# A two-layer attention and SwiGLU block: the values matmuls of a group issued in two halves

**Trace summary.** The page is one execution under the profiler, slowest core; times in us unless marked ns, Lnnn a source line. Parts: engine busy times, 40 slices in busy tenths (PEclk is TensorE's granted clock), DMA queues, the critical chain, the costliest instruction groups (busy, mean ns, idle before and its releaser), DMA issues.

```text
span 1033.1 us, 15910 instructions
## 1 busy us (share of the span) xinstructions
PE 853.4 (83%) x4993; PEld 275.7 (27%) x4993; DVE 808.8 (78%) x897; ACT 678.8 (66%) x1251; POOL 198.0 (19%) x155
## 2 busy tenths in 40 slices
PE   2899988888888888888888888888889987477494
PEld 2444432222221221222122122212222213244253
DVE  6555669999897987989798799979994208898977
ACT  2644338878786786777678678777787776254360
POOL 5267610000000000000000000000000006474844
PEclk9999969999998998999899999989999698697788
DMA  5152131112211112221112212112011101010001
GB/s 148 36 101 64 41 70 21 40 21 57 67 30 42 42 39 58 34 61 30 42 42 58 53 23 58 30 41 71 21 42 43 42 1 53 11 31 10 10 21 31
DMA packets 33731, 44.85 MB, mean 43 GB/s; under 512 B 8340, under 2 KB 23204, under 8 KB 32136
## 3 DMA queue, kind: packets, MB, share of 16 engines
q1 hardware_dynamic: 30408, 42.49, 17.7%
q10 hardware_dynamic: 2784, 1.58, 0.6%
q0 software_dynamic: 480, 0.14, 0.1%
HBM read 26.10 MB, written 13.63 MB: 38 GB/s over the span
## 4 chain that ended last, share of the span: by engine, by line
PE 48%; ACT 19%; DVE 18%; issue 12%; DMA 1%; ACTq 1%; SPq 0%; DVEq 0%
PE ps L1150 25%; ACT probs L731 16%; PE ps L1137 10%; DVE arena L943 5%; PE ps L1018 4%; DVE negmax L843 4%; PE ps L1108 3%; PE ps L1035 3%; DVE qa L927 1%; DVE arena L953 1%; ACTq L730 1%; DMA xres<-_attn_hidden_states_dram 1%; PE ps L999 1%; DVE arena L935 1%; ACT ctx_raw L719 1%
## 5 line engine op out<-in xcount | busy, mean ns | idle before, releaser
L843 DVE TENSOR_REDUCE negmax<-ps 128x1 f32<-128x1024 f32 x512 | 604.3, 1219 | 124.3 <-PE ps L1108 121.8
L731 ACT ACTIVATE probs<-ps 128x512 f32<-128x512 f32 x1024 | 533.3, 604 | 162.2 <-PE ps L1137 157.3
L1137 PE MATMUL ps<-qb,kb 50*128 50x512 bf16 x1024 | 321.0, 394 | 51.6 <-ACT probs L731 49.4
L1108 PE MATMUL ps<-ka,qa 48*128 48x512 bf16 x1024 | 332.6, 393 | 10.3 <-DVE nm_parts L856 7.3
L1150 PE MATMUL ps<-probs,v_st 128*32 128x512 f32 x2048 | 283.4, 626 | 29.9 <-ACT probs L731 9.8
L1137 PEld LDWEIGHTS ps<-qb,kb 50*128 50x128 bf16 x1024 | 78.1, 95 | 377.3 <-ACT probs L731 328.9
L607 POOL TENSOR_TENSOR xnT<-xnT 64x1024 f32<-64x1024 f32 x8 | 19.7, 2467 | 640.7 <-DMA xnT<-r_scr 640.7
L1018 PE MATMUL ps<-xnT,wT 128*128 128x512 f32 x192 | 95.4, 625 | 14.7 <-ACT arena L662 12.4
L587 POOL TENSOR_TENSOR arena<-arena 128x512 f32<-128x512 f32 x48 | 69.5, 1454 | 152.8 <-ACT arena L664 151.8
L1108 PEld LDWEIGHTS ps<-ka,qa 48*128 48x128 bf16 x1024 | 76.1, 94 | 81.7 <-DVE negmax L843 61.6
L1150 PEld LDWEIGHTS ps<-probs,v_st 128*32 128x32 f32 x2048 | 41.0, 109 | 112.1 <-ACT probs L731 97.8
(11 more groups left out here) (109 smaller groups left out, 464.9 us busy)
## 6 DMA issues: line engine op xcount, KB each, us to landing
qa<-q_near SPq DMA_DIRECT2D x16, 256.0 KB, 4.1
qb<-q_near SPq DMA_DIRECT2D x16, 256.0 KB, 4.3
v_st<-arena SPq DMA_DIRECT2D x16, 256.0 KB, 4.0
c_scr<-ctx_raw SPq DMA_DIRECT2D x16, 256.0 KB, 2.1
xres<-_attn_hidden_states_dram SPq DMA_DIRECT2D x8, 256.0 KB, 6.5
q_near<-arena SPq DMA_DIRECT2D x32, 64.0 KB
q_far<-arena SPq DMA_DIRECT2D x32, 64.0 KB
qa<-q_far SPq DMA_DIRECT2D x16, 128.0 KB, 4.1
```

The lines of the kernel that those rows point to most:

```text
L731: nc.scalar.activation(probs[:, g % 2, k, :], ps[:, b_bank(g, k), :], ACT.Exp).then_inc(exp_done, 1)
L843: nc.vector.tensor_reduce(negmax[:, par, h, tt:tt + 1], ps[:, slot:slot + 2, :], AX.XY, ALU.max, negate=True).then_inc(max_taken, 1)
L1108: mm = nc.tensor.matmul(ps[:, 2 * (pos % 2) + half, :], qa[rows, par, h, tt * P:(tt + 1) * P], ka[rows, par, half * CH:(half + 1) * CH], s ...
L1137: nc.tensor.matmul(ps[:, b_bank(g, k), :], kb[rows, par, kt * P:(kt + 1) * P], qb[rows, par, 4 * slot + k, :], start=True, stop=True).then ...
```

**Starting point.**

| what | value |
|---|---|
| median of three runs | 1037.39 us |
| profiled execution, its own time | 1035.08 us |
| its span | 1033.1 us |
| PE busy, of the span | 853.4 us (83%) |
| DVE busy | 808.8 us (78%) |
| ACT busy | 678.8 us (66%) |
| values matmuls (L1150), busy, records | 283.4 us, 2048 |
| second-pass scores (L1137), busy, records | 321.0 us, 1024 |
| first-pass scores (L1108), busy, records | 332.6 us, 1024 |
| exponentials (L731), busy, mean of one | 533.3 us, 604 ns |
| maxima (L843), busy, mean of one | 604.3 us, 1219 ns |
| mean granted clock of TensorE | 0.937 of full |

**Task.**

```python
q = (hidden_states @ Wq.T + bq) * SCALING
k = hidden_states @ Wk.T
v = hidden_states @ Wv.T + bv
q = q.reshape(bsz, tgt_len, NUM_HEADS, HEAD_DIM)
scores = jnp.einsum('bthd,bsd->bhts', q, k)
probs = jax.nn.softmax(scores, axis=-1)
ctx = jnp.einsum('bhts,bsd->bthd', probs, v)
ctx = ctx.reshape(bsz, tgt_len, EMBED_DIM)
return ctx @ Wo.T + bo
```

**Modification.**

`pv` takes a half: it multiplies 256 of the 512 columns of each of its four matmuls. The first half of group g - 1 is issued where the whole was, behind the second score pair of group g, the second half behind the fourth. The semaphore `pv_done` is raised by the second half. The start flag stands on the first half of a unit's first group, the stop flag on the second half of its last. The second pass has three banks, as before.

```diff
-            def pv(i, g):
+            def pv(i, g, half):
...
+                cols = slice(half * CH // 2, (half + 1) * CH // 2)
                 pe.wait_ge(exp_done, 4 * n + 4)
                 if u_g == 0:
                     wait(pe, ctx_taken, 2 * i + par)
                 for q in range(4):
-                    last = nc.tensor.matmul(ps[32 * q:32 * q + 32, 7, :], v_st[:, par, kt, slot, :],
-                                            probs[:, g % 2, q, :], start=(u_g == 0), stop=(u_g == GROUPS - 1))
-                last.then_inc(pv_done, 1)
+                    last = nc.tensor.matmul(ps[32 * q:32 * q + 32, 7, cols], v_st[:, par, kt, slot, :],
+                                            probs[:, g % 2, q, cols], start=(u_g == 0 and half == 0),
+                                            stop=(u_g == GROUPS - 1 and half == 1), skip_group_check=True)
+                if half == 1:
+                    last.then_inc(pv_done, 1)
...
-                    if g > 0:
-                        pv(i, g - 1)
-                    elif not is_first(i):
-                        pv(i - 1, 2 * GROUPS - 1)
+                    before = (i, g - 1) if g > 0 else None if is_first(i) else (i - 1, 2 * GROUPS - 1)
+                    if before:
+                        pv(*before, 0)
...
                             a_half(a + 1, (x + 1) % (2 * A_STEPS), i + 1, k)
+                    if before:
+                        pv(*before, 1)
...
-            pv(PAIRS - 1, 2 * GROUPS - 1)
+            for half in range(2):
+                pv(PAIRS - 1, 2 * GROUPS - 1, half)
```

**After the run.** The kernel now needs 2.9% less time.

The changed kernel took 1009.17 us in the median of four runs (1002.79 to 1022.19), against 1037.22 us before. The ratio is 0.971, with a 95% interval from 0.9625 to 0.9795: faster by 2.9%. The slowest of the four, whose clock fell furthest, counts in the median and not in the ratio. The profiled execution took 1002.79 us (span 1000.8 us, mean granted clock 0.915 against 0.937). The four runs spread far more than those of before, and with the clock: 1002.79 and 1003.26 us at 0.915 and 0.916, 1015.09 us at 0.903, 1022.19 us at 0.892. Only the first of them has a trace, so where in the kernel the others lost their time is not shown.

A forecast was written before the change was run, and what follows sets the result against it. It took a circle through the last exponential and the values matmuls as the bound, with VectorE near its limit; savings of 33 and 6 us less 3 us given back took 1037.4 to about 1001 us, range 980 to 1045 us.

The forecast's parts named there:

- a circle through the last exponential and the whole values group: Layer 0 attention: last exponential releases values matmuls (1.07 us), then third score matmul (0.33 us); groups stand 2.56 us apart.
- 0.4 us of hand-over and two exponentials: Last part of the group's circle, after the score matmul of the next group's third exponential (0.33 us).
- A half takes 0.6 us of TensorE where the whole took 1.0: Values matmuls on PE: estimated 0.6 us for a half against 1.0 us, since fill and hand-over come twice.
- four score pairs of 0.21 us: PE's score work in a group: with two halves it makes 2.05 us of PE, below the 2.56 us period.
- VectorE's floor of 2.36 us: Groups with maxima: the circle shrinks some 0.4 us to 2.15, below VectorE's about 2.36 us, so VectorE sets the pace.
- a pace of 2.42 us: Expected period of groups with maxima, since PE, waiting in order on two engines, won't feed VectorE without gaps.
- 0.14 us a group: Saving in each of the 234 groups with maxima, 33 us in all.
- The 22 groups without maxima save 0.3 us each, 6 us: Groups without maxima: perhaps 0.3 us saved each, 6 us in all, down towards ScalarE's 2.06 us.
- 3 us given back at unit changes: Loss at the unit changes, 3 us, set against the savings of 33 and 6 us.
- The way to a slower kernel: Eight half-column records nearly as long as whole ones: PE needs 2.75 us a group, 1086 us; slower had chance 0.22.

**Why the prediction was right, and where its steps were not.**

The main cause of the measured gain: half of the values work was moved out of a closed circle of waits, into time in which TensorE had waited for ScalarE (49.4 us of idle time before the second-pass scores, at most 2.8 us after). Before, one dependence closed the circle of a group: the last exponential, the whole values group of 1.07 us, the third score matmul, two exponentials, 2.56 us in all. With the second half behind the fourth score pair a quiet group, that is one away from the changes of units and pairs, took 2.21 to 2.26 us. Two runs show that it is the place: with both halves issued at the old place a quiet group took 2.56 us again and the kernel 1055.87 us; with the whole group moved behind the fourth pair a quiet group took 2.39 us and the kernel 1015.18 us. The last 0.18 us need the halves: with the whole group in one piece behind the fourth pair, the first score matmul, its exponential, the fourth score matmul, which needs the bank that this exponential empties, and the whole values group make a new circle of 2.39 us. A half ahead of the third pair is done during that exponential.

Point by point:

- **What bounds the kernel: a circle through the last exponential and the whole values group.** Right. It was gone as soon as values work was moved behind the fourth pair, in both runs that moved it. One reading in it was wrong, without a consequence: "0.4 us of hand-over and two exponentials" counts a part twice. The two exponentials start 0.49 us apart and take 1.09 us together, and under 0.1 us is left for hand-over.
- **A half takes 0.6 us of TensorE where the whole took 1.0, and with four score pairs of 0.21 us that is 2.05 us.** Nearly right for halves that stand apart: 0.57 us each, so 1.14 us against 1.0. Back to back they cost nothing: sixteen records took 1.07 us, as eight did. The score pairs were priced too low: the one behind each half took 0.32 us, so TensorE needed 2.21 us a group and not 2.05.
- **VectorE's floor of 2.36 us and a pace of 2.42 us.** This step failed. The 2.35 us were two maxima with the start after an idle time in them; fed without a gap, five took 5.74 us and stood 1.13 us apart, so the floor is 2.26 us. It is reached only late in a unit; in most quiet groups TensorE's own 2.21 us set the pace. The term "0.14 us a group" was 0.30 to 0.35 us: 53.9 us from 161 quiet groups, where I had 33 us for 234.
- **The 22 groups without maxima save 0.3 us each, 6 us.** They saved 2.6 us. Only the last quiet ones run at 2.21 us; the others among them hold the projections and transposes.
- **3 us given back at unit changes.** This was mis-sized most, and it is why two errors met in a right total. The five places where TensorE's loop over the pairs jumps back gave back 15.8 us, and the 14 places where the maxima are turned round for the second pass 10.1 us, while the unit changes themselves took no longer than before. At such a turn TensorE needs the two parts of the maxima from VectorE, and the values group that stood ahead of this is only half as long there. That it covered the wait fits the sums: with the whole group gone from that place the turns took 95.2 us, against 90.9 with a half there and 80.8 with the whole. At two of the 14 the clock fell as well (0.66 granted from 462 to 467 us, 0.59 from 548 to 552), and the two groups took 1.5 us more than at the turns alike, which makes 3 us of the 10.1.
- **The way to a slower kernel, that eight short records take as long as eight long ones.** It did not come: 0.57 us against 1.00. What came instead I had not named, a cost of the longer program.

That cost was shown from both sides. The halves make one pass of the loop 1745 records long on TensorE, against 1231, and loads of program code, 16 KB each, none from 320 to 740 us before, now came 43 times. At each of the five jumps TensorE stood still twice, for 2.30 to 3.07 us, beginning within 0.5 us of the begin of a load, and went on at the lower clock (0.52 granted from 476 to 483 us). With both halves at the old place, where they gain nothing, the jump places took 92.9 us against 76.4. With TensorE's loop written out the five jump places took 73.0 us and not 92.2, and the kernel 994.01 us; the same writing out of the kernel before changed nothing (1036.5 us against 1035.71). The Trainium skill, "Runtime: NRT & Kernel Launch", section "Instruction fetch mechanics", says that TensorE's program memory holds 128 KiB and is refilled in blocks of 16 KiB, and that a jump to what isn't held has to wait for a load. The loads of 16 KB and the standstills agree. The same section speaks of two blocks that are held; here a pass of 1231 records was repeated with no load from 320 to 740 us, more than two blocks of the 256 instructions that the page gives, so the measurement decides: more was held. But it was not all of the 2048 instructions that the page gives for 128 KiB, if a record is an instruction: a pass of 1745 records had loads all through it.

In sum 702.5 us of groups became 668.2, 34.3 us less, where I had forecast 36. The agreement is luck in part: the gain was forecast too small and the loss too small, and the two errors nearly cancel.

Open: at which length of a pass the loads begin was not tried between 1231 and 1745 records. Why a pair change takes 14 to 16 us for four groups even without a jump of TensorE was not looked into; the other engines kept their loops. How much of the cost of a jump is the standstills themselves and how much the lower clock behind them was not separated.

**What to carry to other kernels.**

When a chain goes round through two engines, look for the piece of work in it that nobody on the circle needs yet, and issue it where that engine would wait; in two pieces, if in one piece it closes the next circle. Price a floor from a stretch in which the engine is really fed back to back, not from pieces that end in a wait. When a change adds instructions to a loop's body, look at the program's own DMA queue before and after: here loads that appeared inside the loop went with standstills at each jump back, and the written-out loop showed what they cost.

**What the runs showed of the hardware.**

- f32 matmuls of 32 output rows in four column positions: sixteen records of 256 columns back to back took the same 1.07 us as eight of 512, so the number of records cost nothing at that length. Standing apart, eight of 256 columns took 0.57 us, and the score pair behind them 0.32 us where the next one took 0.21.
- A loop with 1231 TensorE records in a pass ran with no program loads (320 to 740 us); with 1745 there were 43 in the same stretch and two standstills of 2.30 to 3.07 us at each of the five jumps. Loads without a jump (in that stretch 32 with the halves and the loop written out, 19 with the whole groups and the loop written out) did not slow the quiet groups.
- The granted clock can stay at its lower level while TensorE is busy without a gap: with the loop written out and the halves in place, it was 0.50 from 770 to 800 us with TensorE busy for 30.00 us of it, and a group took 3.95 us where it took 2.21 us at the upper level.
